# Gate, cosine and one-head products of a four-layer graph network rewritten as sums of three fp16 products

### Which function is being tuned?

```python
h = relu(layernorm(x))
# L0: cosine attention
Wh = h @ W.T;  sim = Wh @ Wh.T / (norms * norms.T + 1e-8)
x += softmax(where(adj | eye, sim, -inf)) @ Wh
# L1: 8 attention heads of 64, then one head of 256, then an MLP 256-512-256
#     e = leaky_relu(src[i] + dst[j], 0.2), masked by adj;  softmax(e) @ Wh;  elu
# L2: gated graph network, 5 steps, then an MLP
for _ in range(5):
    a = concat([A @ (s @ in_W.T + in_b), A.T @ (s @ out_W.T + out_b), s])
    r = sigmoid(a @ r_W.T + r_b);  z = sigmoid(a @ z_W.T + z_b)
    h_hat = tanh(concat([a_in, a_out, r * s]) @ h_W.T + h_b)
    s = (1 - z) * s + z * h_hat
# L3: 8 attention heads of 32, batch norm over the nodes, relu
```

### What was edited?

It does four things.

1. Gated network: the gate weights, the neighbour sums, the state and the reset state are kept as fp16 high and low parts instead of rounded fp32. The weights are first multiplied by a power of two, found on the chip from a bound on their size; the sigmoid and tanh undo it with their `scale` operand. The bound, and the sums for the bias, are computed in the MLP stage ahead of it.
2. Cosine layer: the exponentials go to a ring of five fp32 tiles, are masked there, and are split into an fp16 high part (ScalarE) and a remainder (VectorE). Each fp32 aggregation product becomes three fp16 ones. Aggregations of a row block are placed between cosine tiles; three PSUM banks instead of four serve the cosines and three the aggregation.
3. One head: the same split of weights and values. The loop order changes, so that a tile is multiplied into all four banks as soon as its remainder is ready. Its matmul form is allowed up to a spread of 16 instead of 60, and for row sizes inside a range that the chip checks; the cosine layer's check gets an upper limit too.
4. Narrow heads: the row of head h + 2 is made in the middle of head h instead of the row of head h + 1 at its start.

The diff, cut to its core:

```diff
--- before.py
+++ after.py
@@ open_front
-            dve.tensor_reduce(least[:, :], nsq[:, 0:NT - 1], axis=AX.X, op=ALU.min).then_inc(least_ok, 1)
+            c.step(dve.tensor_scalar(fits[:, 0, :], nsq[:, :], 1.0, None, ALU.is_ge))
+            c.step(dve.scalar_tensor_tensor(out=fits[:, 1, :], in0=nsq[:, :], scalar=LONGEST, in1=fits[:, 0, :],
+                                            op0=ALU.is_le, op1=ALU.mult))
+            dve.tensor_reduce(least[:, :], fits[:, 1, 0:NT - 1], axis=AX.X, op=ALU.min).then_inc(least_ok, 1)
...
@@ cosine_long
-        turns = {(0, 7): 0, (0, 8): 1, (0, 9): 2, (0, 10): 3, (1, 3): 4, (1, 4): 5, (1, 5): 6, (1, 6): 7,
-                 (1, 7): 8, (1, 8): 9, (1, 9): 10}
-        converts = {(0, 0): 2, (0, 2): 3, (0, 4): 4, (0, 6): 5, (0, 8): 6, (0, 10): 7, (1, 0): 8, (1, 2): 9, (1, 4): 10}
-        keeps = {(0, 3): 4, (0, 5): 5, (0, 7): 6, (0, 9): 7, (0, 10): 8, (1, 0): 9, (1, 1): 10}
+        whi_ok, wlo_ok, ones_ok, part_ok, phi_ok = (s.sem(k) for k in ("whi_ok", "wlo_ok", "ones_ok", "part_ok", "phi_ok"))
+
+        banks = [(wide[:, :].bitcast(F16), narrow[:, :].bitcast(F16))]
+        turns = {1: 3, 3: 4, 5: 5, 7: 6, 9: 7, 13: 8, 15: 9, 17: 10}
+        converts = {1: 5, 3: 6, 5: 7, 9: 8, 11: 9, 13: 10}
+        keeps = {2: 4, 4: 5, 6: 6, 8: 7, 12: 8, 14: 9, 16: 10}
+        high_parts = {n: (2 * (n - 2), 2 * (n - 2) + 1) for n in range(2, 8)}
+        low_parts = {n: (2 * (n - 4), 2 * (n - 4) + 1) for n in range(4, 10)}
+        sums_behind = {16: 0, 18: 1, 20: 2, 23: 3, 26: 4, 28: 5, 30: 6, 32: 7}
+        finishes = {17: 0, 19: 1, 21: 2, 24: 3, 27: 4, 29: 5, 31: 6}
...
             for t in range(NT):
                 pe.wait_ge(unit_ok, t + 1)
-                if t >= 4:
-                    pe.wait_ge(lo_ok, t - 3)
+                if t >= 3:
+                    pe.wait_ge(lo_ok, t - 2)
                 for f in range(2):
-                    mm = pe.transpose(cosb[t % 4][:, f * 128:(f + 1) * 128], unit[:, t % 3, f * 128:(f + 1) * 128],
+                    mm = pe.transpose(cosb[t % 3][:, f * 128:(f + 1) * 128], unit[:, t % 3, f * 128:(f + 1) * 128],
                                       g.ident[:, :])
                 mm.then_inc(turned, 1)
+                if t in (5, 8):
+                    turn_rows(pe, g, adj, banks, (t - 5) // 3)
             pe.wait_ge(lo_ok, NT)
+            turn_rows(pe, g, adj, banks, 2)
 
             def cosines(c):
                 a, w = CH[c]
                 for t in range(NT):
                     n = NT * c + t
-                    if n >= 4:
-                        pe.wait_ge(exp_ok, n - 3)
+                    if n >= 3:
+                        pe.wait_ge(exp_ok, n - 2)
                     for q, (p, r) in enumerate(((0, 0), (0, 1), (1, 0))):
                         for k in range(2):
-                            mm = pe.matmul(cosb[n % 4][:, 0:w], uT[p][:, k, t * 128:(t + 1) * 128],
+                            mm = pe.matmul(cosb[n % 3][:, 0:w], uT[p][:, k, t * 128:(t + 1) * 128],
                                            uT[r][:, k, a:a + w], start=q == 0 and k == 0, stop=q == 2 and k == 1)
                     mm.then_inc(cos_mm, 1)
-                    if (c, t) in turns:
-                        turn_rows(pe, g, adj, banks, turns[c, t])
-
-            def add_up(c):
-                for r in range(CH[c][0] // 128, (CH[c][0] + CH[c][1]) // 128):
-                    if r >= 4:
-                        pe.wait_ge(agg_out, r - 3)
-                    off = r * 128 - CH[c][0]
-                    for t in range(NT):
+                    if n in turns:
+                        turn_rows(pe, g, adj, banks, turns[n])
+                    if n in sums_behind:
+                        add_up(sums_behind[n])
+
+            def add_up(r):
+                c = r // 4
+                if r == 0:
+                    pe.wait_ge(ones_ok, 1)
+                    pe.wait_ge(wlo_ok, NT)
+                if r >= 3:
+                    pe.wait_ge(agg_out, r - 2)
+                off = r * 128 - CH[c][0]
+                for t in range(NT):
+                    if r % 4 == 0:
                         pe.wait_ge(pt_ok, NT * c + t + 1)
-                        mm = pe.matmul(ag[r % 4][:, 0:D + 1], pt[c][:, t, off:off + 128], wh[:, t, :],
-                                       start=t == 0, stop=t == NT - 1)
-                    mm.then_inc(agg_mm, 1)
-
-            cosines(0)
-            cosines(1)
-            pe.wait_ge(adj.kept, NT)
-            add_up(0)
-            cosines(2)
-            add_up(1)
+                    hi, lo = (pt[c][:, m, t, off:off + 128] for m in range(2))
+                    pe.matmul(ag[r % 3][:, 0:D + 1], hi, whi[:, t, :], start=t == 0, stop=False)
+                    pe.matmul(ag[r % 3][:, 0:D], hi, wlo[t], start=False, stop=False)
+                    mm = pe.matmul(ag[r % 3][:, 0:D + 1], lo, whi[:, t, :], start=False, stop=t == NT - 1)
+                mm.then_inc(agg_mm, 1)
+
+            for c in range(3):
+                cosines(c)
+            for r in range(8, NT):
+                add_up(r)
             pe.wait_ge(few_ok, 1)
             pe.wait_ge(exp_ok, 3 * NT)
             pe.transpose(cosb[0][0:1, 0:128], adj.fewest[:, :], g.ident[:, :]).then_inc(few_mm, 1)
-            add_up(2)
 
...
+            def high(n):
+                c, t = n // NT, n % NT
+                act.wait_ge(part_ok, n + 1)
+                act.activation(pt[c][:, 0, t, :], ring[:, n % PT_RING, 0:CH[c][1]], ACT.Copy).then_inc(phi_ok, 1)
+
             for c in range(3):
                 w = CH[c][1]
                 for t in range(NT):
                     n = NT * c + t
                     act.wait_ge(cos_mm, n + 1)
                     if t == 0:
-                        act.wait_ge(adj.rows_ok, (ROWS_EARLY, 8, NT)[c])
-                    act.activation(pt[c][:, t, :], cosb[n % 4][:, 0:w], ACT.Exp).then_inc(exp_ok, 1)
-                    if (c, t) in converts:
-                        convert_rows(act, g, adj, converts[c, t])
+                        act.wait_ge(adj.rows_ok, (2, 8, NT)[c])
+                    if n >= PT_RING:
+                        act.wait_ge(pt_ok, n - PT_RING + 1)
+                    act.activation(ring[:, n % PT_RING, 0:w], cosb[n % 3][:, 0:w], ACT.Exp).then_inc(exp_ok, 1)
+                    if n >= 3:
+                        high(n - 3)
+                    if n in converts:
+                        convert_rows(act, g, adj, converts[n])
+                    for i in high_parts.get(n, ()):
+                        if i < NT:
+                            act.activation(whi[:, i, 0:D], wh[:, i, 0:D], ACT.Copy,
+                                           scale=WH_SCALE).then_inc(whi_ok, 1)
+            for n in range(3 * NT - 3, 3 * NT):
+                high(n)
 
...
+            def remainder(n):
+                c, t = n // NT, n % NT
+                dve.wait_ge(phi_ok, n + 1)
+                dve.tensor_tensor(pt[c][:, 1, t, :], ring[:, n % PT_RING, 0:CH[c][1]], pt[c][:, 0, t, :],
+                                  ALU.subtract).then_inc(pt_ok, 1)
+
...
-                        ins.then_inc(pt_ok if n == len(pieces) - 1 else mask_ok, 1)
-                    if (c, t) in keeps:
-                        keep(keeps[c, t])
+                        ins.then_inc(part_ok if n == len(pieces) - 1 else mask_ok, 1)
+                    if NT * c + t >= 1:
+                        remainder(NT * c + t - 1)
+                    for i in low_parts.get(NT * c + t, ()):
+                        if i < NT:
+                            dve.wait_ge(whi_ok, i + 1)
+                            dve.scalar_tensor_tensor(out=wlo[i], in0=wh[:, i, 0:D], scalar=WH_SCALE, in1=whi[:, i, 0:D],
+                                                     op0=ALU.mult, op1=ALU.subtract).then_inc(wlo_ok, 1)
+                    if NT * c + t in keeps:
+                        keep(keeps[NT * c + t])
+                    if NT * c + t in finishes:
+                        finish(finishes[NT * c + t])
                 if c == 1:
                     fewest_neighbours(dve, g, adj, few_ok)
-                if c == 2:
-                    for r in range(0, 4):
-                        finish(r)
-            for r in range(4, NT):
+            remainder(3 * NT - 1)
+            for r in range(7, NT):
                 finish(r)
...
@@ gat, gat_prelude
-SPREAD = 60.0
+SPREAD, ONE_SPAN = 16.0, 2.0 ** 15
+
+
+ONE_LOW, ONE_HIGH, ONE_SCALE = 0.25, 2.0 ** 18, 64.0
...
+                def low(t):
+                    dve.wait_ge(vhi_ok, t + 1)
+                    dve.scalar_tensor_tensor(out=b.vals[1][:, t, :], in0=val[:, t, :], scalar=ONE_SCALE,
+                                             in1=b.vals[0][:, t, :], op0=ALU.mult, op1=ALU.subtract).then_inc(vlo_ok, 1)
+
                 for t in range(NT):
                     dve.wait_ge(wh_mm, t + 1)
                     c_.done(dve.tensor_copy(val[:, t, O:V1], b.f[:, t, 0, :]))
```

(195 more changed lines are left out.)

160 lines of the change are left out of this document (86 added, 74 removed).

### What did one profiled run look like?

How to read it: one execution, slowest core, us unless ns; L and a number is a source line. 1 busy time by engine, 2 the same in 40 slices (tenths; PEclk the granted TensorE clock), 3 DMA queues, 4 the chain that set the end, 5 groups by cost and what they waited for, 6 DMA issues and landing times. The chain is left out here.

```text
span 1191.8 us, 19356 instructions
## 1 busy us (share of the span) xinstructions
PE 1017.9 (85%) x7490; PEld 792.1 (66%) x7490; DVE 694.6 (58%) x1128; ACT 451.4 (38%) x763; POOL 253.2 (21%) x190
## 2 busy tenths in 40 slices
PE   4899974899996879979899999999999967378883
PEld 4688832799995657837468577685776845268882
DVE  4373266889894646034525446355463537699964
ACT  5641045666662521053323233332332223544532
POOL 1000002688882000020100000000000020167870
PEclk9799987899998998979799999999999988779997
DMA  7000010000000000050000000000000000000001
GB/s 295 7 1 1 1 37 0 2 1 0 0 1 29 2 0 1 1 160 1 1 1 1 1 0 0 0 0 0 0 0 1 1 18 3 0 2 1 0 2 48
DMA packets 14630, 18.40 MB, mean 15 GB/s; under 512 B 4346, under 2 KB 12434, under 8 KB 14556
## 3 DMA queue, kind: packets, MB, share of 16 engines
q1 hardware_dynamic: 14284, 17.20, 4.3%
q10 hardware_dynamic: 272, 0.26, 0.1%
HBM read 16.07 MB, written 1.39 MB: 15 GB/s over the span
## 5 line engine op out<-in xcount | busy, mean ns | idle before, releaser
L1216 DVE SCALAR_TENSOR_TENSOR gat8h_neg<-gat8h_row,gat_hj,g_AT 128x586 f16<-128x586 f32 (+1 forms) x176 | 146.9, 914 | 20.1 <-PE gat8h_ag L1072 15.6
L1063 PE MATMUL gat8h_ag<-gat8h_vv,gat8h_neg 128*128 128x260 f16 x792 | 146.1, 276 | 10.3 <-ACT gat8h_vv L1164 10.3
L1065 PE MATMUL gat8h_ag<-gat8h_vv,g_AT 128*128 128x130 f16 x792 | 141.2, 221 | 0.0
L2055 PE MATMUL steps_sums<-g_AT,ggnns_nm 128*128 128x512 f16 (+1 forms) x660 | 131.3, 358 | 7.5 <-DVE ggnns_nm L2280 4.8
L2082 PE MATMUL steps_gate<-steps_uv,ggnns_gw 128*128 128x512 f32 (+1 forms) x540 | 125.8, 372 | 0.0
L1434 DVE SCALAR_TENSOR_TENSOR gat3h_neg<-gat3h_row,gat_hj,g_AT 128x1354 f16<-128x1354 f32 x72 | 111.2, 1621 | 8.2 <-ACT gat3h_copied L1395 7.8
L2055 PEld LDWEIGHTS steps_sums<-g_AT,ggnns_nm 128*128 128x128 f16 x660 | 63.9, 99 | 72.2 <-DVE ggnns_nm L2280 5.9
L1307 PE MATMUL gat3h_ag<-gat3h_vv,gat3h_neg 128*128 128x132 f16 x968 | 95.3, 225 | 17.8 <-POOL gat3h_neg L1352 9.6
L2082 PEld LDWEIGHTS steps_gate<-steps_uv,ggnns_gw 128*128 128x128 f32 x540 | 95.6, 189 | 16.4
L1307 PEld LDWEIGHTS gat3h_ag<-gat3h_vv,gat3h_neg 128*128 128x128 f16 x968 | 90.8, 100 | 22.2 <-POOL gat3h_neg L1352 10.7
L1308 PE MATMUL gat3h_ag<-gat3h_vv,g_AT 128*128 128x66 f16 x968 | 94.4, 197 | 0.0
(11 more groups left out here) (372 smaller groups left out, 1850.7 us busy)
## 6 DMA issues: line engine op xcount, KB each, us to landing
cos_space<-in_adj_dram SPq DMA_DIRECT2D x6, 677.0 KB, 15.9
cos_early<-in_adj_dram SPq DMA_DIRECT2D x4, 677.0 KB, 10.7
out_dram<-g_x SPq DMA_DIRECT2D x5, 256.0 KB
g_x<-in_x_dram SPq DMA_DIRECT2D x2, 512.0 KB, 5.3
l_mw<-in_L_lin_dram SPq DMA_DIRECT2D x2, 512.0 KB, 4.1
pre_wst<-in_r_WT_dram SPq DMA_DIRECT2D x1, 768.0 KB, 6.9
pre_wst<-in_z_WT_dram SPq DMA_DIRECT2D x1, 768.0 KB, 8.7
pre_wst<-in_h_WT_dram SPq DMA_DIRECT2D x1, 768.0 KB, 8.8
```

Of the source, the lines that this page charges most:

```text
L1063: pe.matmul(out[:, 0:4 * V1], neg[c][:, t, off:off + 128], vv[e][:, t, 0:4, :], start=t == 0, stop=False)
L1065: pe.matmul(out[:, 2 * V1:4 * V1], g.AT[:, t, i * 128:(i + 1) * 128], vv[e][:, t, 4:6, :], start=False, stop=False)
L1216: dve.scalar_tensor_tensor(out=neg[c][:, t, 0:valid[c]], in0=line(c), scalar=hj[:, t, bass.ds(h, 1)], in1=g.AT[:, t, starts[c]:starts[c] + ...
L2055: mm = pe.matmul(sums[number[("sum", c, m)] % 2][:, 0:w], nm[p][:, t, f * 128:(f + 1) * 128], adj[:, t, a:a + w], start=t + p == 0, stop=t ...
```

### How long did it take before?

| what | value |
|---|---|
| median of 3 runs | 1192.67 us (1192.65 to 1193.92) |
| the profiled execution's own time | 1193.63 us |
| its span | 1191.8 us |
| TensorE busy | 1017.9 us (85%) |
| VectorE busy | 694.6 us (58%) |
| ScalarE busy | 451.4 us (38%) |
| GpSimd busy | 253.2 us (21%) |
| mean granted TensorE clock | 0.928 of full speed |
| cosine stage: cosines begin, last aggregation product | 40.3 us, 148.2 us |
| one-head stage: first and last aggregation product | 450.2 us, 504.8 us |
| one-head stage: first four masked maxima on VectorE (512 columns) | 2.74 us together |
| gated steps: first and last gate product | 611.1 us, 961.4 us |
| TensorE busy from 700 to 800 us, granted clock | 98.06 us, 1.00 |
| narrow heads: VectorE busy on its masked maxima, idle before them | 111.2 us, 8.2 us |

### What was expected?

TensorE at full clock was taken to bound the gated steps, VectorE the one-head stage and the first cosine chunk. Savings of 18 + 9 + 8 + 2 = 37 us gave 1156 us, range 1145 to 1172 us.

### Did it help?

Faster: a run takes 1.6% less time than it did.

The changed kernel takes 1173.63 us (median of 4 runs, 1168.97 to 1177.86) beside 1193.3 us before (1192.65 to 1193.92): a ratio of 0.9836, 95% interval 0.9803 to 0.9869. It is 20 us faster, where 37 us were forecast, and the time lies outside the range of 1145 to 1172 us. The four times of the changed kernel also lie 8.9 us apart, those of the kernel before 1.3 us.

The account below looks back on a forecast made before the run.

Parts of the forecast that it names:

- Gate products in fp16: Gated steps: 720 wide products save 17.6 ns each and 360 narrow ones 15.6 ns each, 18 us in all.
- So matmul time there is end time.: Gated steps: TensorE is busy without gaps at the full granted clock, so the 18 us saved there shorten the kernel.
- turns VectorE-bound: Cosine stage, first chunk: VectorE work near 2.9 us a tile against 2.1 us gives back about 7 us; net saving 8 us.
- the 15 us of TensorE time: Aggregations: three fp16 products at 325 ns replace one fp32 product at 454 ns, removing about 15 us in each.
- an idle stretch of VectorE: Weight setup before the gated steps: its sums move into VectorE's idle time, so it stays neutral within 1 us.
- One head: One-head stage: VectorE becomes the limit, 42 us plus 2 us of tail against 55 us; net saving 9 us.
- the check in the prelude: One-head stage: the extra check in its prelude gives back 2.5 us.
- the slow side of the forecast: One-head stage: scores spreading above 16 run the row-wise branch, guessed at 1300 us in all; chance of slower 0.04.
- Narrow heads: Narrow heads: making rows in the middle of a head touches a stage VectorE already fills, saving 2 us.

### Why was the prediction wrong?

The direction held; the size was off by half, and 1173.63 us lies just outside the range. The main cause is the cosine stage, which was to save 8 us and saved nothing: its rewrite leaves one pair of PSUM banks for the turned adjacency rows, so TensorE waited 9.6 us for VectorE's copies and ran part of the stage at a lower clock. Another 5.7 us are lost ahead of the cosines and behind the stage. With a second pair of banks, and the one wait that lending them needs, the kernel took 1162.64 us instead of 1173.63. The second cause, of nearly the same size, is the gated steps, which saved 10 us where 18 were forecast. Point by point:

- **Gate products in fp16.** The forecast took 17.6 ns off a wide product and 15.6 ns off a narrow one. Measured: 233 to 216 ns and 153 to 140 ns. The 138 ns of the forecast for a narrow fp16 product were misread: 44 of them in 6.33 us, less a 0.17 us tail, are 140 ns each. Per step that is 144 x 17 + 72 x 13 ns, near 3.4 us, 17 us in all. The Trainium skill, TensorE: Matmul & The Clock Gate, section "Back-to-back issue gap", gives N/2.4 + 2.5 ns for an isolated product, near 216 ns at 512 columns; the trace agrees. The same section's sustained figure of about 131 ns at 512 columns does not show here.
- **"So matmul time there is end time."** This is the step that failed in the gated steps. Before, TensorE was 97 to 98% busy in them, which hid that at the end of each step a chain on ScalarE and VectorE (bias, sigmoid, reset, high part, low part, and the update of the chunk before) took as long as the products that covered it, or a little longer: the next step's sums already waited 1.21 us. Shorter products uncovered it further. These sums now wait 1.69 us and the reset-state products 0.69 us, and of the 3.4 us only 1.95 us a step arrived (pitch 74.67 to 72.72 us), 10 us of 18 in all. Leaving out one VectorE operation of the update, with all matmuls as they were, took 1.76 us off the pitch, so the chain sets it.
- **The cost of undoing the scale was left out of the sum.** Reading the scale from a tile makes each wide sigmoid and tanh 778 ns long instead of 690 ns. They lie on that chain: with a constant scale the pitch is 72.16 us, so this is 2.8 us of the 7.3 us that were uncovered in the five steps. The Trainium skill, ScalarE: Activation LUTs, section "What ACT_TABLE_LOAD costs", says that each pointer operand of one value per partition adds about 93 ns; the trace's 88 ns agrees.
- **Cosine stage, "turns VectorE-bound".** Wrong limiter. The forecast added up VectorE's work and let it give back 7 us. But the same VectorE work fits when TensorE's transposes alternate between two pairs of banks: the wait for copied rows falls from 9.6 to 0.7 us, and the whole kernel by 11 us. From the first cosine product to the reading of the last aggregation result it was 108.5 us before, 102.9 us as changed, and 90.9 us with two pairs. That is 17.6 us saved, more than the 15 us of TensorE time that the forecast took out, so VectorE's work gave nothing back. With one pair VectorE itself stood idle much of the time, 31.8 us in all before its remainders, for high parts that ScalarE had not yet made. What the sum ignored is that the old stage turned the rows through two pairs of banks and the new one has one. With the old stage put back into the changed kernel the time was 1173.31 us against 1173.63, so as changed it was worth nothing that can be told from the spread.
- **Ahead of the cosines and behind them.** The sum had no term for either. The first cosine product starts 3.5 us later than before; with the old stage put back it starts 0.7 us later, so 2.7 us come from the new stage, which turns the first adjacency rows ahead of the cosines. Behind the stage 3 us are lost: VectorE stands idle 4.95 us on leaving the rewritten stage, 1.91 us on leaving the old one put back, and 4.55 us with two pairs. What that idle time is stays open.
- **The clock.** The forecast had one clock. From 43.8 to 95 us the mean granted clock was 0.90 in one execution of the stage, 0.78 in another, and 1.00 with two pairs of banks. It fell behind gaps of 1.9 to 3 us in which TensorE stood, to 0.50, which is the level of 1.2 GHz instead of 2.4 GHz, but not behind each of them: behind three of four in the first execution, behind all four in the second. Twelve cosine products took 3.96 us behind one such gap and 2.98 us behind another, where the clock stayed at 1.00. This goes with the spread of 8.9 us: with the old stage, or with two pairs, the runs agree within 2 us.
- **Work moved into "an idle stretch of VectorE".** The forecast took the setup of the gate weights as neutral. The stretch was there, 23 us long, but the work could only start when the last load had landed, 16.5 us after the stage's first product, and it takes 10.6 us. VectorE came to the first output tile 4.5 us late, TensorE then waited 2.4 us, the granted clock fell to 0.50, and the next 16 products took 5.31 us instead of 3.62. The stage grew by 4.6 us; without the two reductions that give the bound it took 47.2 us, against 47.5 before the change. In other executions with both reductions the stage grew by only 1.5 us, with a shorter wait and the clock at 1.00, so the 4.6 us are the upper end.
- **One head.** Right in size, not in its limiter. The forecast was 9 us net, and up to the MLP's first product 9.6 us came off; the products' stretch went from 55.0 to 42.6 us, where 44 us were forecast, and the check in the prelude cost 2.2 us of the 2.5 forecast. But the forecast let VectorE set the pace. In the trace TensorE is busy for all of these 42.6 us with no wait behind the first product, and VectorE ends its last remainder 2.5 us before TensorE starts its last product. The two are close: a wide tile takes VectorE 1.27 us and TensorE, in twelve products of 110 ns, 1.32 us. The matmul branch was taken, so the slow side of the forecast, a spread above 16, did not arise.
- **Narrow heads.** 2 us were forecast; the products' stretch went from 117.3 to 114.3 us. All behind the steps fell by 7.2 us; the other 4 us, spread over the second MLP and the next prelude, were not tried and stay open.

The three costs found (bank pair, reductions, scale operand) are separate: with all three taken away the kernel took 1155.33 us, beside 1156 us forecast. The agreement is partly luck. In that kernel the stretch up to the wide heads' first product is 12.2 us shorter than before, where 8 us were forecast, though 1.5 us of it are lost again in the wide heads' prelude, and the stretch behind the steps gains more than forecast too; these make up for the gated steps, where the pitch of 72.15 us instead of 74.67 us is 12.6 us in five steps and not 18.

### What carries over to other kernels?

When a change makes the busiest engine's work shorter, look for the chain that ran beside it with no slack; that an engine is 98% busy does not say how far behind the next limit is. Count buffers as well as time: a PSUM pair taken from a producer ties it to every job queued ahead of the copy that frees it. Work moved into another stage's idle time fits only between the arrival of its last input and the first job that it must not delay. And a stage that came out at the forecast time may have done so with another limiter than the forecast named.

### What did the runs show of the hardware?

- Rounded-fp32 products did not run at the pace of their columns: 233 ns at 512 and 153 ns at 330 columns against 216 and 140 ns in fp16. Their weight loads are recorded at 188 ns each against 98 ns in fp16.
- The same instructions with nearly the same waits (the single pair of banks, 9.6 and 9.4 us) ran at a mean granted clock of 0.90 and of 0.78 in two executions, and ended 5.5 us apart.
- At one place of the MLP stage the granted clock stayed at 1.00 behind waits of 1.51 and 1.71 us of TensorE and fell to 0.50 behind waits of 1.92 and 2.36 us, in executions of the same code. In the cosine stage it stayed at 1.00 behind one wait of 2.20 us and fell behind another of 2.20 us.
